# Choosing the experts batch by batch inside the attention stage, and a shorter stage between attention and the shared expert

### What does this kernel compute?

```python
h = layernorm(x) * (1 + ca) + sa                  # x: 8 batches x 1024 x 256, all f32
x = x + ga * linear_attention(h, W_qkv, W_out)    # causal, 16 heads of 16
h = layernorm(x) * (1 + cb) + sb                  # "second norm"
logits = h @ gate_w                               # 32 experts
topk_ids = argmax(logits, axis=-1)                # one expert per row, the first of equals
xs = h * sigmoid(max(logits, axis=-1))
order = argsort(topk_ids)                         # rows sorted by expert
d = ragged_swiglu(xs[order], routed weights)      # each row through its own expert
x = x + gb * (swiglu(h, shared weights) + d[argsort(order)])
```

### Which lines change?

`route` loses its choice of experts: a new function `choose` does it on VectorE for one batch of 8 tiles, at step 5 of the next batch. The second norm works by half batches: the reciprocal root of tiles 0 to 3 is taken at step 6 of the own batch, that of tiles 4 to 7 at step 2 of the next; the four pairs are normed at steps 6 and 7 of the own batch and 2 and 3 of the next, and transposed and multiplied by the gate one step later. The shared weights are loaded during attention's batch 1; in `route` their low part is split between VectorE and GpSimd. The shared stage's first two groups of rows are loaded in `route`, and the scan of the counts is done in the shared stage, ahead of its first chunk. In the routed stage TensorE's sequencer reads each tile's expert once, and takes the weight slot as expert % 2.

```diff
+    def second(b, i, at, first, last):
+        for u in range(PB):
+            if i == (at, at + 1, at + 4, at + 5)[u] % TB:
+                before = (at, at + 1, at + 4, at + 5)[u] >= TB
+                if before and not first:
+                    return b - 1, u
+                if not before and not last:
+                    return b, u
+        return None
...
-                    if 2 <= i < 2 + PB and not first:
-                        norm2(b - 1, i - 2)
+                    normed = second(b, i, TB - 2, first, last)
+                    if normed:
+                        norm2(*normed)
...
-                    if 3 <= i < 3 + PB and not first:
-                        logits(b - 1, i - 3)
+                    if turned:          # turned = second(b, i, TB - 1, first, last)
+                        logits(*turned)
...
+            def choose(b):
+                T = bass.ds(b * TB, TB)
...
+                wait(dve, "lg_out", pairs(b, PB - 1))
+                link(dve.tensor_reduce(top[:, T], LG[:, T, :], AX.X, ALU.max), 1)
+                link(dve.tensor_tensor(chosen[:, :, :], LG[:, T, :], top[:, T]..., ALU.is_equal), 2)
+                link(dve.tensor_tensor(chosen[:, :, :], chosen[:, :, :], less, ALU.mult), 3)
+                link(dve.tensor_reduce(first_e[:, T], chosen[:, :, :], AX.X, ALU.min), 4)
+                dve.tensor_tensor(onehot[:, T, :], less, first_e[:, T]..., ALU.is_equal)
...
-                    if i == 2 and not first:
-                        wait(dve, "mv2", tiles(b - 1, TB - 1))
-                        rsqrt(dve, rstd2[:, :], mean2[:, :, 1], work2[:, :], bits2[:, :], s["newton2"], ...)
+                    if i == 2 and not first or i == 6 and not last:
+                        of, half = (b - 1, 1) if i == 2 else (b, 0)
+                        ts = slice(half * TB // 2, (half + 1) * TB // 2)
+                        wait(dve, "mv2", tiles(of, ts.stop - 1))
+                        rsqrt(dve, rstd2[:, ts], mean2[:, ts, 1], work2[:, ts], bits2[:, ts], s["newton2"], ...)
...
+                    if i == 5 and not first:
+                        choose(b - 1)
...
 def route
-                sp.dma_start(sw_raw[:, :], sw_d).then_inc(sw_in, 16)
+                for n in range(2):
+                    sp.dma_start(early_rows[n][:, :, :], h2_t[:, n * 4:n * 4 + 4, :]).then_inc(early_rows_in[n], 16)
...
-                act.activation(sw_hi[:, :], sw_raw[:, :], ACT.Copy).then_inc(sw_hi_done, 1)
+                act.activation(sw_hi[:, 0:cut], sw_raw[:, 0:cut], ACT.Copy).then_inc(sw_hi_done, 1)
+                act.activation(sw_hi[:, cut:WEL], sw_raw[:, cut:WEL], ACT.Copy).then_inc(sw_hi_done, 1)
...
-                pool.tensor_tensor(sw_lo[:, :], sw_raw[:, :], sw_hi[:, :], ALU.subtract).then_inc(sw_lo_done, 1)
+                pool.tensor_tensor(sw_lo[:, cut:WEL], sw_raw[:, cut:WEL], sw_hi[:, cut:WEL], ALU.subtract)
...
-                dve.tensor_reduce(top[:, :], LG[:, :, :], AX.X, ALU.max).then_inc(topped, 1)
-                link(dve.tensor_tensor(big[:, :, :], LG[:, :, :], col(top[:, :], NT, X), ALU.is_equal))
-                link(dve.tensor_tensor(big2[:, :, :], big[:, :, :], row(expert_less[:, :], NT, X), ALU.mult))
-                link(dve.tensor_reduce(first_e[:, :], big2[:, :, :], AX.X, ALU.min))
-                dve.tensor_tensor(onehot[:, :, :], row(expert_less[:, :], NT, X), col(first_e[:, :], NT, X), ALU.is_equal).then_inc(hot, 1)
+                dve.tensor_tensor(sw_lo[:, 0:cut], sw_raw[:, 0:cut], sw_hi[:, 0:cut], ALU.subtract)
                 dve.wait_ge(summed, 1)
-                link(dve.tensor_copy(tile_sum[:, :, :], pC[:, :, :].rearrange("p t x -> p x t")))
-                link(dve.tensor_tensor_scan(upto..., tile_sum..., tile_sum..., 0.0, ALU.add, ALU.max))
+                dve.tensor_copy(tile_sum[:, :, :], pC[:, :, :].rearrange("p t x -> p x t"))
...
 def shared
+                        if first and n == 0 and not half:
+                            link(dve.tensor_tensor_scan(upto..., sums, sums, 0.0, ALU.add, ALU.max))
+                            dve.wait_ge(gb_in, 16 * B)
...
 def routed
+                    for lag in (1, 3):
+                        if not behind(lag) and k - lag not in experts:
+                            experts[k - lag] = tile_expert(it, k - lag)
-                        gate_up(it, k - 1)
+                        gate_up(it, k - 1, experts[k - 1])
```

More of the change, by code:

```diff
@@ L110, in build @@
         expert_i = keep("expert_i", [P, SLOT_TILES], I32)
-        parity_i = keep("parity_i", [P, SLOT_TILES], I32)
         start_i = keep("start_i", [P, X], I32)
@@ L115, in build @@
         LG = keep("LG", [P, NT, X])
+        onehot = keep("onehot", [P, NT, X], BF16)
+        top, first_e = keep("top", [P, NT]), keep("first_e", [P, NT])
+        iota_f = keep("iota_f", [P, SLOT_TILES])
+        sw_raw = keep("sw_raw", [P, WEL])
+        sw_in = whole.enter_context(nc.semaphore("sw_in"))
         noted = whole.enter_context(nc.semaphore("noted"))
@@ L125, in build @@
             upto = ranks.enter_context(nc.sbuf_tensor("upto", [P, X, NT], F32))
-            onehot = ranks.enter_context(nc.sbuf_tensor("onehot", [P, NT, X], BF16))
-            iota_f = ranks.enter_context(nc.sbuf_tensor("iota_f", [P, SLOT_TILES], F32))
+            tile_sum = ranks.enter_context(nc.sbuf_tensor("tile_sum", [P, X, NT], F32))
+            early_rows = [ranks.enter_context(nc.sbuf_tensor(f"early_rows{n}", [P, 4, E], F32)) for n in range(2)]
+            early_rows_in = [ranks.enter_context(nc.semaphore(f"early_rows_in{n}")) for n in range(2)]
+            gb_in = ranks.enter_context(nc.semaphore("gb_in"))
             with ExitStack() as scope:
@@ L139, in attention @@
     X1, ident, LG = g["X1"], g["ident"], g["LG"]
+    onehot, top, first_e, iota_f = g["onehot"], g["top"], g["first_e"], g["iota_f"]
+    sw_raw, sw_d, sw_in = g["sw_raw"], g["sw_d"], g["sw_in"]
     x_t, h2_t, xs_t, ys_t, mod_d = g["x_t"], g["h2_t"], g["xs_t"], g["ys_t"], g["mod_d"]
@@ L188, in attention @@
     odd_even = sb("odd_even", [P, 2])
+    expert_less = sb("expert_less", [P, X])
+    chosen = sb("chosen", [P, TB, X])
     v_pad = [sb(f"v_pad{n}", [P, 2, HP, 3, D]) for n in range(2)]
@@ L197, in attention @@
         wq_raw = tb("wq_raw", [P, EC, 3 * E])
+        iota_i = tb("iota_i", [P, SLOT_TILES], I32)
         wmod, cT, sT = tb("wmod", [P, EC, 6 * E]), tb("cT", [P, EC, B]), tb("sT", [P, EC, B])
@@ L275, in _ @@
                 dve.wait_ge(zeroed, 5)
-                dve.wait_ge(made, 7)
+                dve.wait_ge(made, 8)
+                dve.tensor_copy(iota_f[:, :], iota_i[:, :]).then_inc(zeroed, 1)
+                dve.wait_ge(zeroed, 6)
+                dve.tensor_scalar(expert_less[:, :], iota_f[:, 0:X], float(X), None, ALU.subtract)
                 dve.tensor_reduce(odd_even[:, :], blocks[:, :, :].rearrange("p (h e) d -> p e h d", e=2)[:, :, :, 0],
@@ L335, in attention @@
              "newton2 xn2_done lg_out sc_selected k_done_el q_el h2_scaled h2_done "
-             "q_spread norm2_ready below S_added")
+             "q_spread norm2_ready below S_added chosen_step")
     s = {n: sem(n) for n in names.split()}
@@ L372, in body @@
             def body(b, first, last):
-                if not first:
-                    wait(sp, "h2_done", pairs(b - 2, PB - 1))
-                    sp.dma_start(sc[:, :, :], mod_d[bass.ds(b - 1, 1), 0:2, :].broadcast_to([P, 2, E])).then_inc(sc_in, 16)
                 if not last:
+                    if first:
+                        sp.wait_ge(bc_in, 16)
+                    wait(sp, "h2_done", pairs(b - 1, PB - 1))
+                    sp.dma_start(sc[:, :, :], mod_d[bass.ds(b, 1), 0:2, :].broadcast_to([P, 2, E])).then_inc(sc_in, 16)
+                    if isinstance(b, int) and b == 1:
+                        sp.dma_start(sw_raw[:, :], sw_d).then_inc(sw_in, 16)
                     for n in range(3):
@@ L518, in body @@
                             wait(pe, "wo_step", b * 3 + 3)
-                        if 3 <= i - 1 < 3 + PB and not first:
-                            free = ("lg_out", pairs(b - 1, i - 4))
+                        turned = second(b, i - 1, TB - 1, first, last) if i else (b - 1, 0)
+                        if turned:
+                            free = ("lg_out", pairs(*turned))
                         else:
@@ L527, in body @@
                         sums(b, i - 1)
-                    if 3 <= i < 3 + PB and not first:
[L529 to L534, removed]
+                    turned = second(b, i, TB - 1, first, last)
+                    if turned:
+                        free = ("lg_out", pairs(b - 1, 2)) if last and i == 4 else ("x1_done", tiles(b, min(i - 2, -1) if last else i - 2))
+                        h2_transpose(*turned, free)
                     if not last:
@@ L566, in norm2 @@
             def norm2(b, u):
-                wait(act, "norm2_ready", b + 1)
```

(114 more changed lines are left out.)

33 lines of the change are left out of this document (8 added, 25 removed).

### What does the profiler show before the change?

The page is one execution under the profiler, slowest core; times in us unless marked ns, Lnnn a source line. Parts: engine busy times, 40 slices in busy tenths (PEclk is TensorE's granted clock), DMA queues, the critical chain, the costliest instruction groups (busy, mean ns, idle before and its releaser), DMA issues. The chain is left out here.

```text
span 1541.6 us, 31918 instructions
## 1 busy us (share of the span) xinstructions
PE 1318.6 (86%) x10032; PEld 1118.6 (73%) x10033; DVE 782.3 (51%) x1544; ACT 633.4 (41%) x1149; POOL 803.8 (52%) x689
## 2 busy tenths in 40 slices
PE   3787989898989898736999689898989889969997
PEld 2676878787878787624787578787878778758886
DVE  3687676777676767645776412121212112115666
ACT  2554656666666666522232223232323223223332
POOL 1333646565655656350357665646654555514664
PEclk7898999999999999957999889999999999989998
DMA  9200202020202020032145544354453544423443
GB/s 333 99 2 4 87 8 84 7 82 7 82 14 75 14 75 14 21 95 82 54 141 172 169 134 164 122 177 135 164 163 125 174 139 148 141 91 100 143 140 110
DMA packets 95017, 157.63 MB, mean 102 GB/s; under 512 B 7528, under 2 KB 72552, under 8 KB 94832
## 3 DMA queue, kind: packets, MB, share of 16 engines
q1 hardware_dynamic: 59216, 98.62, 19.2%
q0 software_dynamic: 11008, 33.57, 6.8%
q10 hardware_dynamic: 24736, 24.68, 5.0%
HBM read 103.85 MB, written 52.99 MB: 102 GB/s over the span
## 5 line engine op out<-in xcount | busy, mean ns | idle before, releaser
L1455 POOL TENSOR_TENSOR w_hi<-raw,nought 128x1024 fp32r<-128x1024 f32 x64 | 121.2, 1893 | 186.0 <-DMA raw<-in_rw 172.7
L1592 DVE TENSOR_TENSOR r_prod<-r_U,r_act_g 128x512 f32<-128x512 f32 x84 | 58.1, 692 | 266.6 <-ACT r_act_g L1554 266.6
L1511 PE MATMUL r_D<-w_down,aT 128*128 x672 | 159.2, 380 | 1.7 <-ACT r_ys L1568 1.7
L1457 POOL TENSOR_TENSOR w_lo<-raw,w_hi 128x1024 fp32r<-128x1024 f32 x64 | 151.6, 2369 | 5.0
L1554 ACT ACTIVATE r_act_g<-r_G 128x512 f32<-128x512 f32 x84 | 50.2, 597 | 247.4 <-PE r_U L87 247.4
L687 POOL TENSOR_SCALAR_AFFINE_SELECT A<-A 128x1536 f32<-128x1536 f32 x64 | 99.2, 1549 | 93.5 <-ACT A L623 93.5
L1511 PEld LDWEIGHTS r_D<-w_down,aT 128*128 128x128 f32 x672 | 121.3, 191 | 15.2 <-issue 2.3
L666 POOL TENSOR_TENSOR q_odd_even<-qT,odd_even 128x256 f32<-128x256 f32 x132 | 86.5, 676 | 84.3 <-DVE qT L745 83.8
L1070 POOL DMA_INDIRECT slot_rows<-s_to_scale,s_where x64 | 72.1, 1127 | 83.5 <-DVE s_where L1221 65.5
L85 PE MATMUL r_G<-w_hi,x_lo 128*128 x168 | 76.8, 457 | 34.3 <-POOL w_lo L1457 31.4
L85 PE MATMUL pQ<-h_hi,wq_lo 128*128 128x256 f32 x264 | 82.1, 311 | 24.0 <-DVE h_lo L730 20.2
(11 more groups left out here) (214 smaller groups left out, 3953.8 us busy)
## 6 DMA issues: line engine op xcount, KB each, us to landing
raw<-in_rw SPq DMA_DIRECT2D x64, 512.0 KB, 5.4
w_down<-in_rw SPq DMA_DIRECT2D x32, 512.0 KB, 3.7
slot_rows<-X SPq DMA_DIRECT2D x24, 512.0 KB, 6.3
r_rows<-slot_rows ACTq DMA_DIRECT2D x44, 256.0 KB, 2.9
slot_results<-r_ys ACTq DMA_DIRECT2D x42, 256.0 KB, 3.0
X<-in_x SPq DMA_DIRECT2D x8, 1024.0 KB, 12.5
h_rows<-h POOLq DMA_DIRECT2D x32, 256.0 KB, 2.6
s_rows<-h_rows SPq DMA_DIRECT2D x16, 512.0 KB, 4.4
```

The lines of the kernel that those rows point to most:

```text
L1455: pool.tensor_tensor(w_hi[:, k, w], raw[k][:, w], nought[:, :].broadcast_to([P, W3]), ALU.add).then_inc(w_lead, 1)
L1457: pool.tensor_tensor(w_lo[:, k, w], raw[k][:, w], w_hi[:, k, w], ALU.subtract).then_inc(w_ready, 1)
L1511: mm = pe.matmul(pD[:, 0:E], aT[k % 2][:, j, :], w_down[:, bass.ds(slot, 1), j * E:(j + 1) * E].rearrange("p a w -> p (a w)"), start=j == ...
```

### What were the times without the change?

| | us |
|---|---|
| profiled execution | 1543.38 |
| its span | 1541.6 |
| TensorE matmul (PE) busy over the span | 1318.6 |
| VectorE (DVE) busy | 782.3 |
| ScalarE (ACT) busy | 633.4 |
| GpSimd (POOL) busy | 803.8 |
| stretch 40 to 580: PE busy of 540 us | 474.81 |
| the same stretch: DVE busy | 385.05 |
| stretch 660 to 700: PE busy of 40 us | 10.92 + 3.57 |
| stretch 920 to 1300: PE busy of 380 us | 357.56 |

### Faster or slower?

Slower: a run takes 2.2% more time than it did.

The changed kernel takes 1577.21 us (median of 4 runs, 1576.61 to 1580.93) against 1542.06 us before in the same runs. The ratio is 1.0215, 95% interval 1.0192 to 1.0238: slower by about 35 us, where 5 us faster was forecast.

What follows compares the result with a forecast made beforehand. TensorE was taken as the bound in the attention loop, with VectorE's in-order work able to hold it up. 28 us less at the seam and 23 more in the loop gave 5 us faster: 1537 us, range 1524 to 1552.

Steps and rivals of the forecast that it cites:

- the end of attention gets 28 us shorter: Seam between attention and the shared expert: the shared stage's first transpose near 678 us instead of 706.45, 28 us earlier.
- the register reads of the routed stage: Routed stage: TensorE's sequencer makes fewer register reads, which the prediction counted as nothing.
- root and choice stand one behind the other at step 6: Attention loop: beyond the slack TensorE pays some 3.2 us per batch, about 23 us in seven batches.
- the slack: Attention loop: how long VectorE may be held before TensorE waits for h_lo, put at about 2.6 us.
- VectorE's hold: Attention loop, step 6: root and choice together need about 4.5 us, near 6 if one is stretched.
- one share of 3.2 us: Attention loop: what one batch pays beyond the slack, some 3.2 us, counted in seven batches.
- The strongest way to the other side: Attention loop: stretched instructions make VectorE 8 us late; TensorE pays 5.4 us seven times, 38 us; 1552 us; slower 0.23.

### Why was the prediction wrong?

The main cause: VectorE's new work in the attention loop, the second reciprocal root and the choice of experts, holds back the low part h_lo that TensorE multiplies next. With both taken out of the loop (the second norm as before, its pairs included) and the rest of the change kept, the kernel took 1537.7 us against 1545.3 before; with both in, 1577.2 against 1542.1. Six passes over a batch took 448.5 us without either, 467.8 us with the choice alone, 479.4 us with the second root and its moved pairs, and 491.2 us with both. The moved pairs are not the main cause: with root and choice put at other places and the pairs still moved, the kernel took 1550.1 us.

- That the end of attention gets 28 us shorter: right. From the last root to the shared stage's first transposes it took 51.9 us before and 22.7 us after, 29.2 us less, with the scan inside a wait of VectorE as forecast.
- That the register reads of the routed stage count as nothing: right. From those transposes to the end it took 835.1 us before and 834.4 us after.
- That root and choice stand one behind the other at step 6 and TensorE pays what goes beyond the slack: the right mechanism, with three wrong sizes.
- First size: VectorE's hold was put at 4.5 to 6 us and was 6.9 us. The root took 2.5 us; the choice, put at 2 us, took 4.4. At the end of attention, with GpSimd idle, its five instructions take 2.2 us. In the loop two of them are stretched from 0.42 to about 1.2 us by two GpSimd instructions, and 0.15 to 0.23 us pass at most hand-overs. The prediction allowed for one stretched instruction; the root of the kernel before already had two (1.26 and 1.45 us).
- Second size: the slack, by which VectorE may be held before TensorE waits for h_lo, was put at 2.6 us, taken from step 2. At step 6 it is 6.88 - 5.55 = 1.3 us, and 5.08 - 3.75 = 1.3 us where the choices were done after the loop. So TensorE's wait was 5.5 us a pass, where 3.2 were forecast. TensorE is later at step 2: in the kernel before it waits 1.59 us there for wo_lo, the low part of the output weights that VectorE makes right ahead of the root, and starts its output products 0.1 us after the root (588.12 and 587.99). At step 6 it started them 1.1 us before the choice (597.92 and 599.03), and that 1.2 us is the difference in slack.
- Third size, left out altogether: the clock. After the wait TensorE works at the lower level of its granted clock (0.50, 1.2 GHz) for some 5 us. Its busy time for the same 4584 matmuls grew by 19.2 us in six passes, 3.2 us a pass. It could have been read ahead: the kernel before shows such a dip behind six of its seven shorter waits of 2.4 us at step 2, while the prediction counted the waits alone.

So a pass lost 7.7 us (46.3 / 6) instead of 3.2: 5.5 from the wait for h_lo and 3.2 from the clock, less 1.0 from smaller changes of other waits. The first pass and the last, with the end of the loop, added 17.6 us (63.9 - 46.3), where the forecast had nothing for the first pass's root and one share of 3.2 us for the last. With root and choice taken out of the loop these two parts took 210.2 us against 209.6 before, so they too hang on that work. Loss 63.9 less gain 29.2 and 0.7 is the 34 us by which the profiled span grew.

The strongest way to the other side had been named (VectorE 8 us late, TensorE paying 5.4 us seven times, 1552 us): that hold and that wait came nearly so, and the clock and the two outer passes are what lies above its time.

Open: how much of what the root and the choice cost a better place could save. With both moved to other waits of VectorE the kernel took 1550.1 us, 27 us less than the change, but the root and the choice were not moved one at a time to find where each costs least.

### What carries over to other kernels?

Before work is moved from a stretch where TensorE waits into a loop where TensorE is the bound, the slack has to be read at the very step it goes to, between the end of the producer and the start of its consumer; the engine's busy share does not show it (VectorE was busy 315 of 445 us here and had some 1.3 us to spare at that step). Cost a small instruction in the loop by its neighbours there, not by its size: a GpSimd instruction that runs alongside can triple it. And a wait of TensorE can cost more than its length: behind the waits of 5.5 us here the matmuls ran at the lower clock for some 5 us.

### What did the runs show of the hardware?

The stretching went with the place: around step 6 two GpSimd instructions run, of 1.3 and 1.55 us, and whichever stood there, root or choice, one of its instructions in each took 1.2 to 1.5 us. With the choice ahead of the root it was two instructions of the choice and the root stayed at 2.5 us; with the choice gone it was two instructions of the root, which then took 5.0 us. So taking 4.4 us of work away shortened the hold by only 1.9 us.

Which ones are stretched is told apart too. In the choice, the comparison with the maximum took 1.18 us and the comparison that makes the one-hot matrix 1.26 us, both with two inputs. The reduction kept its 0.42 us, also where it ran wholly inside a GpSimd instruction of 1.27 us (from 594.50, inside 594.21 to 595.48, with root and choice moved to other waits). The Trainium skill, SBUF — State Buffer, section "Who interferes with whom", says that a VectorE instruction with two SBUF inputs contends with a GpSimd instruction that reads SBUF, that the port pair the two share is an exclusive lock, and that on this chip a reduction never contends. By that rule, the trace agrees: 1.18 and 1.26 us against 0.42 us for the instructions with two inputs with GpSimd idle, and 0.42 us in both cases for the reduction. The changed kernel has a larger sample: its product S<-S_sum,blocks took 0.41 to 0.43 us 20 of 49 times between 142 and 640, and 0.91 to 1.40 us the 29 times that it started well inside a GpSimd instruction; each of these ended 0.27 to 0.29 us after that instruction. Two input tiles are not always needed: the root's bits<-work has one and took 1.29 us beside GpSimd where the choices were done after the loop.

The granted clock fell behind waits of only 2.4 us. In the kernel before, TensorE stood still from about 592 to 594.4, after 4 us of nearly full work (3.87 of 4 us in 588 to 592; windows of 2 us, the clock again third from the end):

```profile
590.00:592.00 2.00, 1.99 (x34) 1.70 (x24) 1.86 (x5) 0.00 (x0) 1.53 (x1) 1.00 0.00 0
592.00:594.00 2.00, 0.00 (x0) 0.00 (x0) 1.86 (x7) 0.75 (x2) 0.00 (x0) 1.00 0.00 0
594.00:596.00 2.00, 1.61 (x10) 1.65 (x11) 1.49 (x5) 0.34 (x1) 1.28 (x1) 0.77 0.00 0
596.00:598.00 2.00, 2.00 (x16) 1.62 (x18) 1.96 (x4) 1.14 (x3) 1.26 (x1) 0.50 0.00 0
598.00:600.00 2.00, 1.47 (x15) 0.66 (x8) 1.97 (x5) 0.36 (x2) 1.34 (x3) 0.88 0.24 84
```

The clock fell to 0.50 when TensorE was already busy again, and came back about 4 us after the wait. It did not fall behind every such wait: after the one that ended at 149.47 it stayed at 1.00 for 4 us.
